# Stacking the split q and k by transfers inside SBUF, and masking a whole PSUM bank with one matmul

**Profile.** One profiled execution on the slowest core, in us unless ns is written; L12 is line 12 of the kernel. 1 busy time (PEld: TensorE's weight loads), 2 busy tenths in 40 slices (PEclk: granted clock), 3 DMA queues, 4 the chain that ended last, 5 costly groups with the idle time before them and its releaser, 6 DMA issues.

```text
span 5527.8 us, 67520 instructions
## 1 busy us (share of the span) xinstructions
PE 3909.1 (71%) x23040; PEld 2568.6 (46%) x23040; DVE 3446.0 (62%) x6145; ACT 2103.3 (38%) x3731; POOL 625.7 (11%) x484
## 2 busy tenths in 40 slices
PE   3577768676677776768676786766777767686766
PEld 2344536354363544536444363543535445364433
DVE  2357576665757657576565756657576575765657
ACT  1243344433335343343433444333353433434343
POOL 0001102011020100102011010110201011020111
PEclk8777788887788887888777887877888888887778
DMA  2110101001010011100001010110100101000100
GB/s 79 26 24 24 28 24 21 8 24 28 24 28 16 12 26 24 28 24 13 17 24 28 24 25 4 24 28 24 28 17 10 26 24 28 24 14 14 24 2 2
DMA packets 65088, 123.29 MB, mean 22 GB/s; under 512 B 9498, under 2 KB 58802, under 8 KB 59954
## 3 DMA queue, kind: packets, MB, share of 16 engines
q1 hardware_dynamic: 64692, 118.27, 8.9%
HBM read 87.83 MB, written 30.41 MB: 21 GB/s over the span
## 4 chain that ended last, share of the span: by engine, by line
issue 37%; PE 36%; DVE 14%; ACT 7%; POOL 3%; DMA 2%; SPq 1%; DVEq 0%; ACTq 0%; POOLq 0%
PE ps_bb L741 5%; DVE sb_hst L1091 4%; PE ps_am L560 4%; PE ps_sc L510 3%; PE ps_bc L717 2%; PE ps_sc L508 2%; PE ps_bc L718 2%; PE ps_bc L719 2%; DMA sb_ks<-part_scratch 2%; PE ps_sc L535 2%; ACT sb_tmp L1373 1%; PE ps_am L562 1%; POOL sb_parts L1611 1%; PE ps_sc L533 1%; PE ps_bc L695 1%
## 5 line engine op out<-in xcount | busy, mean ns | idle before, releaser
L932 DVE TENSOR_REDUCE sb_mx<-ps_sc 128x4 f32<-128x1024 f32 (+1 forms) x384 | 462.9, 1221 | 626.3 <-PE ps_sc L510 621.9
L508 PE MATMUL ps_sc<-sb_mask_qk,sb_identb 128*128 128x128 bf16 x2048 | 469.8, 282 | 520.7 <-DMA sb_ks<-part_scratch 428.1
L695 PE MATMUL ps_bc<-sb_hst,sb_ident 128*128 128x512 f32 x1024 | 620.8, 738 | 257.2 <-DVE sb_hst L1100 256.1
L1091 DVE TENSOR_TENSOR_SCAN sb_hst<-sb_da,sb_dbu 128x1024 f32<-128x1024 f32 x256 | 598.8, 2339 | 0.0
L1373 ACT ACTIVATE sb_tmp<-ps_sc 128x768 f32<-128x768 f32 x512 | 410.7, 810 | 364.4 <-PE ps_sc L541 359.2
L508 PEld LDWEIGHTS ps_sc<-sb_mask_qk,sb_identb 128*128 128x128 bf16 x2048 | 267.8, 133 | 605.5 <-DMA sb_ks<-part_scratch 346.2
L510 PE MATMUL ps_sc<-sb_ks,sb_qs 72*128 72x256 bf16 (+1 forms) x2048 | 490.0, 327 | 0.0
L1621 POOL TENSOR_TENSOR sb_nb_acc<-sb_nb_acc,sb_brow 128x512 f32<-128x512 f32 x256 | 335.3, 1310 | 1218.2 <-ACT sb_brow L1508 1218.2
L695 PEld LDWEIGHTS ps_bc<-sb_hst,sb_ident 128*128 128x128 f32 x1024 | 213.3, 225 | 495.6 <-DVE sb_hst L1100 330.0
L1117 DVE TENSOR_TENSOR sb_dbu<-sb_brow,sb_u 128x1024 f32<-128x1024 f32 x256 | 314.1, 1232 | 205.7 <-ACT sb_brow L1464 203.9
L671 PE MATMUL ps_bb<-sb_bcp,sb_pick 96*128 96x512 bf16 x512 | 228.8, 447 | 233.1 <-ACT sb_x_yn L1464 135.1
(11 more groups left out here) (206 smaller groups left out, 7544.6 us busy)
## 6 DMA issues: line engine op xcount, KB each, us to landing
sb_qs<-part_scratch SPq DMA_DIRECT2D x96, 384.0 KB
sb_ks<-part_scratch SPq DMA_DIRECT2D x96, 384.0 KB
part_scratch<-sb_parts SPq DMA_DIRECT2D x192, 128.0 KB, 2.3
sb_xin<-in_x SPq DMA_DIRECT2D x16, 256.0 KB, 27.2
out_y<-sb_nb_acc SPq DMA_DIRECT2D x16, 256.0 KB, 2.4
sb_da<-in_w SPq DMA_DIRECT2D x1, 1024.0 KB
sb_dbu<-in_gate_up SPq DMA_DIRECT2D x1, 1024.0 KB
sb_hst<-in_gate_up SPq DMA_DIRECT2D x1, 1024.0 KB
```

Source lines behind the costliest of these rows:

```text
L508: mm(dst[:, (j + 1) * n - P:(j + 1) * n], identb[:, :], mask_qk[:, :], start=True, stop=False, skip_group_check=True)
L695: last = mm(bc.buf("y")[:, d * T:(d + 1) * T], ident[:, :], hsr.buf(use)[:, j * T:(j + 1) * T], start=False, stop=(g == NCH - 1 and j == 1))
L932: V.tensor_reduce(mx[:, 2 * s + qt, h0:h0 + 2 * T // n], sc.buf(use).rearrange("p (h k) -> p h k", k=n), AX.X, ALU.max, negate=True).then_ ...
L1091: V.tensor_tensor_scan(hsr.buf(use), dar.buf(use), dbr.buf(use), 0.0, ALU.mult, ALU.add)\
```

**Starting point.**

| | before |
|---|---|
| median of 3 runs | 5528.89 us (5528.84 to 5535.56) |
| profiled execution: time, span | 5529.57 us, 5527.8 us |
| PE, DVE, ACT, POOL busy, share of the span | 71%, 62%, 38%, 11% |
| mean granted TensorE clock | 0.803 |
| DMA: moved, packets | 123.29 MB, 65088 |
| L508, the mask matmul of the maximum pass | 2048 matmuls, 469.8 us busy, 520.7 us idle before |

**Reference program.**

```python
x = x + L0_attn(layernorm(x))    # causal attention, rotary q and k
# L0_ffn: y = layernorm(x); y = y + attention(layernorm(y)); y = y + top-2 of 8 experts
x = x + L0_ffn(layernorm(x))
x = x + mamba(layernorm(x))      # L1_attn: state space scan, 16 states
x = x + moe(layernorm(x))        # L1_ffn: top-4 of 16 experts

score = einsum('bhqd,bhkd->bhqk', q, k) / sqrt(8)
score = where(causal, score, -inf)
out   = einsum('bhqk,bhkd->bhqd', softmax(score), v)
```

**Patch.** Weights and tables are loaded or copied so that the projections of q and k give rows in the order (dimension, head). The 128 rows of a part then fill 8 rows of `qs` or `ks`, 16 heads in each, in the order in which they lie: 18 transfers from SBUF to SBUF for each attention, three as soon as a part is there, replace six stores, a wait for them, and six gathers. The maxima go from `mparts` into `qs` directly, one transfer for each of their two parts. In the two passes one identity matmul writes the masks of half a PSUM tile's heads (2 or 4 of 128 columns each, spread over the bank), where there was one for each head.

```diff
-PART_DMAS = STACK_DMAS = 2 * NPART
-W_READY = 17
+STACK_DMAS = 2 * NPART * NPART
+W_READY = 23
...
+            *((by_head[n], inp[name]) for n, name in enumerate(("wqT", "wqsT", "wkT", "wksT"))),
+            *((by_head[4 + n], inp["c_attn"][:, n * C:(n + 1) * C]) for n in range(2)),
...
                     for i in range(NPART):
-                        for w in range(2):
+                        for w, dst in enumerate((qs, ks)):
                             sp.wait_ge(*split[(a * NPART + i) * 2 + w])
-                            sp.dma_start(part_dram[w, i].rearrange("d h t -> h d t"), parts[:, w, i, :])\
-                              .then_inc(parts_out.sem, 16)
-                    sp.wait_ge(*copied[a])
-                    for i in range(NPART):
-
-                        rows = slice(i * NPART * HD, (i + 1) * NPART * HD)
-                        q_part = part_dram[0, i].rearrange("d h t -> d (h t)")
-                        sp.dma_start(qs[rows, :, :].rearrange("r h t -> r (h t)"),
-                                     q_part.unsqueeze(0).to_broadcast([NPART, HD, H * T])).then_inc(stacked.sem, 16)
-                        sp.dma_start(ks[rows, :, :], part_dram[1].rearrange("j d h t -> (j d) h t"))\
-                          .then_inc(stacked.sem, 16)
+                            for j in range(NPART):
+                                row = ((i, j) if w == 0 else (j, i))
+                                row = (row[0] * NPART + row[1]) * HD
+                                sp.dma_start(dst[row:row + HD, :, :], parts[:, w, i, :]).then_inc(stacked.sem, 16)
...
-                        sp.dma_start(max_dram[:, :, cols].rearrange("i h t -> h i t"), mparts[:, :, cols])\
-                          .then_inc(max_out.sem, 16)
-                        sp.wait_ge(*max_copied[NSEQ * a + s])
-                        sp.dma_start(qs[KS:KM, :, cols], max_dram[:, :, cols]).then_inc(max_in[s].sem, 16)
+                        for i in range(2):
+                            sp.dma_start(qs[KS + i:KS + i + 1, :, cols], mparts[:, i, cols]).then_inc(max_in[s].sem, 16)
...
+                half = len(heads) // 2
+                q0 = s * S + qt * P
                 for j, h in enumerate(heads):
-                    q0 = s * S + qt * P
-
-                    mm(dst[:, (j + 1) * n - P:(j + 1) * n], identb[:, :], mask_qk[:, :],
-                       start=True, stop=False, skip_group_check=True)
+
+                    if j % half == 0:
+                        bank = dst[:, j * n:(j + half) * n].rearrange("p (h k) -> p h k", k=n)
+                        mm(bank[:, :, n - P:n], identb[:, :], mask_qk[:, :].unsqueeze(1).to_broadcast([P, half, P]),
+                           start=True, stop=False, skip_group_check=True)
...
+                masks = mask_kq[:, :].unsqueeze(1).to_broadcast([P, 2, P])
+                early, late = (dst[:, lo:lo + 2 * n].rearrange("p (h q) -> p h q", q=n) for lo, n in ((0, S), (2 * S, P)))
+                mm(early[:, :, 0:P], identb[:, :], masks, start=True, stop=False, skip_group_check=True)
+                mm(late, identb[:, :], masks, start=True, stop=False, skip_group_check=True)
...
+            for dst, src in zip(by_dims, by_head):
+                V.tensor_copy(dst.rearrange("c (d h) -> c d h", d=HD), src.rearrange("c (h d) -> c d h", d=HD))\
+                    .then_inc(w_ready, 1)
```

More of the change, by code:

```diff
@@ L278, in build_program @@
         gT = dtin[0:E1, :]
-        part_dram = nc.dram_tensor("part_scratch", (2, NPART, HD, H, T), BF16, kind="Internal").ap()
-        max_dram = nc.dram_tensor("max_scratch", (2, H, T), BF16, kind="Internal").ap()
         ps_sc = ctx.enter_context(nc.psum_tensor("ps_sc", [P, 2, 2 * T], F32))
@@ L325, in build_program @@
         p2_ready, p3_ready = signal("p2_ready", 4), signal("p3_ready", 4)
-        parts_out = signal("parts_out", 2 * PART_DMAS * 16)
         stacked = signal("stacked", 2 * STACK_DMAS * 16)
         m1_ready = signal("m1_ready", 4)
-        max_out = signal("max_out", 4 * 16)
-        max_in = [signal(f"max_in{s}", 2 * 16) for s in range(NSEQ)]
+        max_in = [signal(f"max_in{s}", 4 * 16) for s in range(NSEQ)]
         xbias_ready = signal("xbias_ready", 1)
@@ L349, in build_program, with by_dim @@
         act_steps = Steps(sem("act_steps"), STEPS_ACT)
+        def by_dim(rows):
+            return rows.rearrange("(h d) n -> d h n", d=HD)
         raw_w1, raw_gu = da, (dbu, hst)
+        by_head = [tmp[:, (4 + n) * C:(5 + n) * C] for n in range(6)]
+        by_dims = [wq[:, :], wqs[:, :], wk[:, :], wks[:, :], c_attn[:, 0:C], c_attn[:, C:2 * C]]
         W_RAW = [
+            *((by_head[n], inp[name]) for n, name in enumerate(("wqT", "wqsT", "wkT", "wksT"))),
+            *((by_head[4 + n], inp["c_attn"][:, n * C:(n + 1) * C]) for n in range(2)),
             (raw_w1[:].rearrange("p a b -> p (a b)"), inp["w1"]),
@@ L362, in build_program @@
             (ks[KS:KM, :, :], inp["ones"]),
[L363 to L366, removed]
+            (wv[:, :], inp["wvT"]), (wo[:, :], inp["woT"]), (qk_bias[:, :], by_dim(inp["qk_bias"])),
+            (bv[:, :], inp["bv"]), (bo[:, :], inp["bo"]), (cos[:, :], by_dim(inp["cos"])), (sin[:, :], by_dim(inp["sin"])),
+            (c_attn[:, 2 * C:3 * C], inp["c_attn"][:, 2 * C:3 * C]), (c_proj[:, :], inp["c_proj"]),
             (ln1[:, :], inp["ln1"]), (ln2[:, :], inp["ln2"]), (ln_g[:, :], inp["ln_g"]), (ln_b[:, :], inp["ln_b"]),
@@ L403, in front @@
                                   for part in (p1_ready, p2_ready, p3_ready) for w in range(2)))
-                copied = counted(*(parts_out.at(it, 16 * PART_DMAS * (a + 1)) for a in range(2)))
                 maxima = counted(*(sc.released(it, ("mT", a, s)) for a in range(2) for s in range(NSEQ)))
-                max_copied = counted(*(max_out.at(it, 16 * (n + 1)) for n in range(2 * NSEQ)))
                 xin_read = counted(norm_a.at(it, 1), xbias_ready.at(it, 1))
@@ L529, in scores @@
                 if g == 0:
-                    pe.wait_ge(*max_in[s].at(it, 16 * (a + 1)))
+                    pe.wait_ge(*max_in[s].at(it, 32 * (a + 1)))
+                masks = mask_kq[:, :].unsqueeze(1).to_broadcast([P, 2, P])
+                early, late = (dst[:, lo:lo + 2 * n].rearrange("p (h q) -> p h q", q=n) for lo, n in ((0, S), (2 * S, P)))
+                mm(early[:, :, 0:P], identb[:, :], masks, start=True, stop=False, skip_group_check=True)
+                mm(late, identb[:, :], masks, start=True, stop=False, skip_group_check=True)
                 for j in range(2):
                     h, s0 = 2 * g + j, s * S
-                    mm(dst[:, j * S:j * S + P], identb[:, :], mask_kq[:, :],
-                       start=True, stop=False, skip_group_check=True)
-                    mm(dst[:, j * S:(j + 1) * S], ks[0:KM, h, s0:s0 + P], qs[0:KM, h, s0:s0 + S],
+                    mm(early[:, j, :], ks[0:KM, h, s0:s0 + P], qs[0:KM, h, s0:s0 + S],
                        start=False, stop=True, skip_group_check=True)
@@ L538, in scores @@
                     h, s0 = 2 * g + j, s * S + P
-                    cols = dst[:, 2 * S + j * P:2 * S + (j + 1) * P]
-                    mm(cols, identb[:, :], mask_kq[:, :], start=True, stop=False)
-                    last = mm(cols, ks[0:KM, h, s0:s0 + P], qs[0:KM, h, s0:s0 + P], start=False, stop=True)
+                    last = mm(late[:, j, :], ks[0:KM, h, s0:s0 + P], qs[0:KM, h, s0:s0 + P],
+                              start=False, stop=True, skip_group_check=True)
                 last.then_inc(sc.sem_full(use), 1)
@@ L1344, in first_parts @@
             def first_parts(it, a):
-                act.wait_ge(*parts_out.at(it, 16 * PART_DMAS * a))
+                act.wait_ge(*stacked.at(it, 16 * STACK_DMAS * a))
                 for k, (which, src) in enumerate((("q", qf), ("k", kf))):
```

**Estimate beforehand.** The prediction took TensorE's wait for the stacked q and k to be on the path: 7.7 us saved 32 times is 246 us, so 5529 - 246 = 5283 us, between 5110 and 5760; faster 0.62, within 0.2% 0.03, slower 0.35.

**Effect.** Change in run time: +1.7%.

The changed kernel took 5623.69 us, median of 4 runs (5619.16 to 5629.27), against 5528.88 us before: a ratio of 1.0169, 95% interval 1.0151 to 1.0187. It is 95 us slower.

The account below looks back on a forecast made before the run.

Parts of the forecast that it names:

- The wait is the place where the change acts: First matmul of each attention's maximum pass: TensorE idles for the gather of stacked q and k, 428.1 us over 32 times.
- the case that nearly all of the wait goes: Stacking transfers limited only by issue: nearly all of the 428 us would go, time about 5120 us.
- The same 30 us of moving, begun earlier: Stacking of q and k: 18 transfers at 79 GB/s, begun at 2279.4 not 2287, landing 7.7 us earlier, 32 times.
- The rival: Stacking transfers writing 8 partitions, not 24: 52 GB/s, 45 us, landing 7.5 us later, 5769 us; slower given 0.35.
- almost nothing: Merged mask matmuls: 128 columns take 0.10 us, 256 take 0.22 us, weight loads hidden, columns unchanged, so hardly any saving.
- their shorter way: Row maxima sent directly into the stack: claimed off the path, since the scores begin with a half that came long before.

**Why the prediction was wrong.**

- **The wait is the place where the change acts: right.** The prediction looked for the gain in TensorE's idle time at the first mask matmul of an attention, where it waits for the 72 stacked rows of `qs` and `ks`. This was 428.1 us before and 562.6 us after. With the eight rows of each transfer written nine partitions apart it fell to 31.5 us and the time to 5099 us, so this wait decides the outcome in both directions; 5099 us is within 21 us of the 5120 us that the prediction named for the case that nearly all of the wait goes.
- **"The same 30 us of moving, begun earlier": this step failed.** The prediction carried the average rate of the old gather, 79 GB/s, over to transfers of another shape. They ran at 57 GB/s: in the attention read from the trace 42.7 us passed from the first issue to the first mask matmul, where about 30 were expected and 38.2 had been needed with the scratch in DRAM. The earlier start, 8 us, was real, but nearly 13 us more of moving outweighed it. So the direction was wrong; the measured 5624 us lies inside the range, which was wide enough for both directions.
- **The main cause, shown:** each transfer writes eight neighbouring partitions, and neighbours share the way in. The same 18 transfers, with the same bytes, packets and number of busy engines, written to partitions nine apart, ran at about 160 GB/s and the kernel took 5099 us; two apart they ran at 94 to 116 GB/s and it took 5208 us (one run); as neighbours 57 GB/s and 5624 us. Whether four or eight neighbours share a way the three rates don't tell. The Trainium skill, SBUF — State Buffer, section "Door 1: The DMA port swizzle", gives four neighbours one port of 27.2 GB/s. An estimate from that figure is 54, 109 and 218 GB/s for the two, four and eight ports of these three; the first two agree with the 57 and the 94 to 116 GB/s measured, while the third was not reached, and no run shows what held it at 160.
- **Issuing many transfers ahead didn't help.** Eleven were issued within some 7 us, in which about three are moved at 2.3 us each. Consecutive ones go to other rows (0 to 7, then 8 to 15), and still the rate was 57 GB/s throughout, as if they were served one after another. The Trainium skill, SBUF — State Buffer, section "Can I just issue two DMAs to hit both halves?", says that two concurrent transfers, one at partition 0 and one at partition 64, were only 6% faster than one, since they serialize; this trace agrees.
- **The rival was the true case.** That a transfer writes eight partitions in place of 24 was named as the way to the slow side, with 52 GB/s, a rate that no row gave, and 5769 us. The rate measured was 57 GB/s. The stack landed 4.5 and 5.6 us later in the two attentions read (42.7 for 38.2 us, 42.9 for 37.3 us), where the rival had 7.5 us, and over the whole run the waits grew by 134.5 us, where it had 240. It got a chance of 0.35 against 0.62, although no row read before spoke against it.
- **Given back: some 40 us** (134.5 of waiting less 95 of time), for which the prediction had almost nothing. With the mask matmuls put back one per head the kernel took 5648 us, so merged masks are worth about 25 us by the medians, and some 11 us in the two executions that were profiled. The rest goes along with the clock: between a stack's landing and the next attention's first issue the run spent 3901 us before, 3859 us after and 3868 us with the masks one per head, and in a stretch read in all three the mean granted clock was 0.78, 0.85 and 0.85. The prediction had no term for it, and no run shows what raised it. Before the change no engine shows a wait for the transfer of the row maxima, so their shorter way is not seen to give any; it was not run alone.

**What to carry to other kernels.**

Cost a transfer by which partitions it writes, not by its bytes alone: 128 KB into eight neighbouring partitions took 2.3 us here, and the same 128 KB into eight partitions nine apart about 0.8 us. Where the order of rows is free, as in a contraction, lay them so that each transfer strides over the partitions; it cost nothing here and turned 1.7% slower into 7.7% faster. Don't carry an average rate over from transfers of another shape: the 79 GB/s of a gather into 24 rows became 57 GB/s with eight neighbouring rows, and 160 GB/s with eight that lie apart.

**What was not expected of the hardware.**

- In the changed kernel the issuing queue itself is held: the first eleven of 18 transfers are issued at 0.6 to 0.7 us each, the others at some 2.3 us. The later issues take as long as a transfer (2.3 us for 128 KB), so here the time of an issue tells the rate of the transfers ahead.
- Whether the eight rows of a transfer were neighbours, two apart or nine apart, the 16 engines stayed at five tenths. The Trainium skill, DMA: Bandwidth & Descriptors, section "Why a DMA increments its semaphore by 16 and not by 1", says that a transfer is spread over the largest number up to 16 that divides the outer dimensions of both sides: 8 for 128 and 8, which agrees.
- The DMA view of the kernel before, 2275 to 2330 us, suggests that its gather (2287 to 2317 us) was slow for another reason:

```profile
DMA  0002035531977978461111211212110000000000
```

From the middle of the gather on only one to two tenths of the engines are busy. By the rule of that section of the Trainium skill the transfers that gather q, whose outer dimensions are 3 (copies of a part) and 24 (rows), get three engines, an estimate of two tenths, which agrees. No run tried a gather that uses more, so this cause is not shown.
